# A tower of feature crosses: chunk 0's rotations picked by TensorE, its h spread by TensorE, three split slots instead of four, and a new order of the first steps

### What does this kernel compute?

```python
# ids (2048, 32); 32 tables of rows of 32 floats; O = 128, H = 64
e = stack([tbl_f[ids[:, f]] for f in range(32)], axis=1)        # (B, 32, 32): the gather

def cin(x, Ws, bs):                 # W0 (128, 32*32), W1 (128, 64*32), W2 (1, 64*32)
    h, directs = x, []
    for i, (W, b) in enumerate(zip(Ws, bs)):
        z = einsum('bhd,bmd,ohm->bod', h, x, W.reshape(O_i, H_i, 32))
        z = relu(z + b[None, :, None])
        if i < 2:
            h, direct = z[:, :64, :], z[:, 64:, :]
        else:
            direct = z
        directs.append(direct)
    return sum(concatenate(directs, axis=1), axis=-1)           # (B, 64 + 64 + 1)

h = concatenate([cin(e, ...), dense_ctx], axis=1)               # (B, 145)
h = relu(h @ W_top1 + b_top1)                                   # 512
h = relu(h @ W_top2 + b_top2)                                   # 256
y = h @ W_top3
```

### What does the change do?

Chunk 0's xrep and first five rotations no longer come from the scratch: TensorE multiplies the gathered rows by 0/1 matrices (24 matmuls, four for each of the six tiles), and ScalarE and VectorE copy the sums. Chunk 0's h is spread by two matmuls with 0/1 weights, and VectorE reads it where it is in PSUM. Layer 0 of chunk 1 moves from ahead of step 0 into it; step 0 has 12 slots. One layer-1 slot in four that were split becomes whole, so three are split. The remainder's work for a quad stands at slot 8 instead of 2, its rows are loaded chunk by chunk, and its matmuls stand at slot 9. Some other places in the order move too.

```diff
-W1_SPLIT = W1_TILES // 2
+W1_SPLIT = W1_TILES // 2 + 2
 
 AHEAD = 2
-
-STREAM = [("L1", 0, 0), ("L1", 0, 1), ("L1", 1, 0), ("L1", 1, 1), ("L0", 0, 0), ("L1", 2, 0), ("L1", 2, 1), ("L0", 1, 0),
-          ("L1", 3, 0), ("L1", 3, 1)]
+PICKS = 2 + ROT // 2
+
+LAYER1 = [("L1", u, half, 0) for u in range(ROT_PAIRS) for half in range(2)]
+STREAM = LAYER1[0:4] + [("L0", 0, 0, 2)] + LAYER1[4:6] + [("L0", 1, 0, 2)] + LAYER1[6:8]
+FIRST_STREAM = (LAYER1[0:4] + [("L0", 0, 0, 1), ("L0", 1, 0, 1)] + LAYER1[4:6] + [("L0", 0, 0, 2)] + LAYER1[6:8]
+                + [("L0", 1, 0, 2)])
 
 
 def forms_of(entry):
-    kind, u, half = entry
-    return "split" if kind == "L1" and half == 1 else "whole"
+    kind, u, half, _ = entry
+    return "split" if kind == "L1" and half == 1 and u >= 1 else "whole"
...
-AT_Z1, AT_Z0 = 3, 9
-AT_H1LO, AT_DIRECT = 5, 6
-AT_V = 6
-
-Z2_PRODUCT, Z2_SUM, Z2_OUT = (1, 0), (1, 0), (1, 4)
+AT_Z0, AT_Z1 = 3, 6
+AT_H1LO, AT_DIRECT = 7, 7
+AT_V = 7
+AT_X_MAIN = {**{(q, 9): q + AHEAD for q in range(1, NQ - AHEAD)}, (0, 6): 1, (0, 11): 2}
+AT_FIRST_Z0 = 7
+
+Z2_PRODUCT, Z2_SUM, Z2_OUT = (1, 3), (1, 5), (1, 6)
...
-XQ_AT = {1: 0, 5: 2, 9: 3}
-XQ_LATE = {1: 1}
+XQ_AT = {1: [0, 1, 2, 3, 4, 5], 2: [6, 7], 4: [8], 5: [9], 6: [10, 11], 7: [12], 8: [13], 9: [14], 10: [15]}
...
-TO_HID1, TO_HID2, TO_Y = [(13, 6), (13, 8), (14, 1), (14, 2)], (15, 3), (15, 5)
-HID1_OUT, HID2_OUT, Y_OUT = {(13, 9): (0, 1), (14, 7): (2, 3)}, (15, 6), (15, 7)
+TO_HID1, TO_HID2, TO_Y = [(13, 9), (14, 1), (14, 2), (14, 3)], (15, 3), (15, 5)
+HID1_OUT, HID2_OUT, Y_OUT = {(14, 3): (0, 1), (14, 7): (2, 3)}, (15, 6), (15, 7)
...
+        self.q = step + ahead
 
 
 def all_slots():
-    layer0, layer1 = ([k for k in STREAM if k[0] == kind] for kind in ("L0", "L1"))
-    slots = [Slot((e, forms_of(e)), step, i) for step in range(-AHEAD, 0) for i, e in enumerate(layer0)]
+    slots = [Slot(e, -1, u) for u, e in enumerate([("L0", 0, 0, 1), ("L0", 1, 0, 1)])]
     for q in range(NQ):
-        stream = STREAM if q + AHEAD < NQ else layer1
-        slots += [Slot((e, forms_of(e)), q, at) for at, e in enumerate(stream)]
+        stream = FIRST_STREAM if q == 0 else STREAM if q + AHEAD < NQ else LAYER1
+        slots += [Slot(e, q, at) for at, e in enumerate(stream)]
...
-PX_AT = {(0, 5): 2, (1, 5): 3, **{(QUAD * k - AHEAD, 2): QUAD - 1 + k for k in range(1, NK)}}
-
-
-def build(nc, table, ids, dense_ctx, w0_d, w0x_d, w1_d, w2_d, bias_d, ones_d,
+PX_AT = {(0, 5): 1, (0, 10): 2, (1, 6): 3, **{(QUAD * k - AHEAD, 8): QUAD - 1 + k for k in range(1, NK)}}
...
+        pick = P[:, P_RING - 1, :, :].rearrange("p t n -> p (t n)").rearrange("p (k n) -> p k n", n=128)
+
+        first_banks, last_banks = ps("first_banks", [128, 4, T]), ps("last_banks", [128, 4, T])
+        pz1, pV = first_banks[:, 0:2, :], first_banks[:, 2:4, :]
+        pz0, pM = last_banks[:, 0:2, :], last_banks[:, 2:4, :]
+
+        def picked(k):
+            banks, k = (first_banks, k) if k < QUAD else (last_banks, k - QUAD)
+            return banks[:, :, GATHERS * D * k:GATHERS * D * k + GATHERS * D]
+
+        def by_blocks(a):
+            return a.rearrange("p (n c) -> p n c", n=REP)
...
-            def load_xq(k):
-
+            def load_xq(q):
+
+                k, c = divmod(q, QUAD)
+                rows = slice(F * c, F * c + F)
                 if k >= XQ_RING:
                     sp.wait_ge(q_done, k - XQ_RING + 1)
-                for c in range(QUAD):
-                    sp.wait_ge(*written(QUAD * k + c))
-                sp.dma_start(XQ[:, k % XQ_RING, :], quad_rows(xs, k, 0)).then_inc(xq_loaded[k % XQ_RING], 16)
+                sp.wait_ge(*written(q))
+                sp.dma_start(XQ[rows, k % XQ_RING, :], xs[q, 0:F, :]).then_inc(xq_loaded[k % XQ_RING], 16)
                 if k >= 1:
                     if k >= 2:
                         sp.wait_ge(px_made, QUAD + k - 1)
-                    sp.dma_start(XQrot[:, :], quad_rows(xs, k, F // 2)).then_inc(xqrot_loaded, 16)
+                    sp.dma_start(XQrot[rows, :], xs[q, F // 2:F // 2 + F, :]).then_inc(xqrot_loaded, 16)
...
+            sp.dma_start(P[:, P_RING - 1, :, :].rearrange("p t n -> p (t n)"), pick_d).then_inc(pick_loaded, 16)
+            write_scratch(sp, 0, range(REP))
             load_late(0)
+            write_scratch(sp, 1, range(REP))
+            load_xrep(1)
+            load_early(1)
+            load_across(1)
             write_scratch(sp, 2, range(REP))
             load_late(1)
             load_xrep(2)
             load_early(2)
+            load_across(2)
...
+                if q == XG_RING and g == 0:
+                    pool.wait_ge(pick_done, PICKS)
...
+                if x.kind == "L1" and x.q == 0:
+                    dve.wait_ge(h_spread, x.half + 1)
+                    other = pV[:, x.half, :]
...
+            for k in range(QUAD, PICKS):
+                dve.wait_ge(pick_done, PICKS)
+                nc.vector.tensor_copy(by_blocks(xrot[:, 0, k - 1, :]), picked(k)).then_inc(copied_v, 1)
+            for x in STEPS[-1]:
+                product(x)
+            px_product(0)
+            px_low(0)
...
-            for q in range(AHEAD):
-                write_scratch(act, q, range(REP // 2, REP))
+            for k in range(QUAD):
+                act.wait_ge(pick_done, QUAD)
+                to = xrep[:, 0, :] if k == 0 else xrot[:, 0, k - 1, :]
+                nc.scalar.copy(by_blocks(to), picked(k)).then_inc(copied_a, 1)
             act.wait_ge(w1f_loaded, 16)
             nc.scalar.copy(W1hi[:, :, :], W1f[:, W1_SPLIT:W1_TILES, :]).then_inc(w_hi, 1)
+            px_high(0)
+            act.wait_ge(bias_loaded, 16)
+            z0_out(0)
             act.wait_ge(w2_loaded, 16)
             nc.scalar.copy(W2hi[:, :, :], w2).then_inc(w_hi, 1)
-            act.wait_ge(bias_loaded, 16)
-            for q in range(AHEAD):
-                px_high(q)
-                z0_out(q)
-                spread_h(q)
 
...
+                    if q < NQ - 1 and x.at == (AT_Z0 if q else AT_FIRST_Z0):
+                        z0_out(q + 1)
+                        spread_h(q + 1)
...
+            pe.wait_ge(pick_loaded, 16)
+            pe.wait_ge(*gathered(0))
+            for k in range(PICKS):
+                for n in range(REP):
+                    rows = slice(F * n, F * n + F)
+                    last = nc.tensor.matmul(picked(k)[:, n, :], pick[rows, k, :], XG[rows, 0, :], start=True, stop=True)
+                last.then_inc(pick_done, 1)
+            pe.wait_ge(copied_v, 2)
+            for x in STEPS[-1]:
+                main(x)
+            pe.wait_ge(w_lo, 1)
+            x_main(0)
+            pe.wait_ge(h_made, 1)
+            for half in range(2):
+                nc.tensor.matmul(pV[:, half, :], pick[0:H, PICKS + half, :], hT, start=True, stop=True).then_inc(h_spread, 1)
             for q in range(NQ):
                 for x in STEPS[q]:
                     main(x)
-                    if x.kind == "L0" and x.u == 1:
-                        x_main(x.q)
+                    if (q, x.at) in AT_X_MAIN:
+                        x_main(AT_X_MAIN[q, x.at])
...
+    pick = np.zeros((128, PICKS + 2, 128), np.float32)
+    for k in range(PICKS):
+        of = np.arange(128) // REP if k == 0 else m[:, k - 1]
+        for n in range(REP):
+            pick[F * n + of, k, np.arange(128)] = 1
+    for half in range(2):
+        pick[F * half + np.arange(128) // REP, PICKS + half, np.arange(128)] = 1
```

More of the change, by code:

```diff
@@ L89, in __init__ @@
     def __init__(self, entry, step, at):
-        (self.kind, self.u, self.half), maker = entry
-        self.split = maker == "split"
+        self.kind, self.u, self.half, ahead = entry
+        self.split = forms_of(entry) == "split"
         self.step, self.at = step, at
-        self.q = step + AHEAD if self.kind == "L0" else step
+        self.q = step + ahead
 def all_slots():
-    layer0, layer1 = ([k for k in STREAM if k[0] == kind] for kind in ("L0", "L1"))
-    slots = [Slot((e, forms_of(e)), step, i) for step in range(-AHEAD, 0) for i, e in enumerate(layer0)]
+    slots = [Slot(e, -1, u) for u, e in enumerate([("L0", 0, 0, 1), ("L0", 1, 0, 1)])]
     for q in range(NQ):
-        stream = STREAM if q + AHEAD < NQ else layer1
-        slots += [Slot((e, forms_of(e)), q, at) for at, e in enumerate(stream)]
+        stream = FIRST_STREAM if q == 0 else STREAM if q + AHEAD < NQ else LAYER1
+        slots += [Slot(e, q, at) for at, e in enumerate(stream)]
     part = 0
@@ L110 @@
 SLOTS = all_slots()
-STEPS = {q: [x for x in SLOTS if x.step == q] for q in range(-AHEAD, NQ)}
+STEPS = {q: [x for x in SLOTS if x.step == q] for q in range(-1, NQ)}
 PARTS = [x for x in SLOTS if x.split]
@@ L203, in build @@
         W0f, W1f = sb("W0f", [128, W0_TILES, 128]), sb("W1f", [128, W1_TILES, 128])
-        W1hi, W1lo = sb("W1hi", [128, W1_SPLIT, 128], F32R), sb("W1lo", [128, W1_SPLIT, 128], F32R)
+        split_tiles = W1_TILES - W1_SPLIT
```

(72 more changed lines are left out.)

25 lines of the change are left out of this document (5 added, 20 removed).

### What does the profiler show before the change?

The page is one execution under the profiler, slowest core; times in us unless marked ns, Lnnn a source line. Parts: engine busy times, 40 slices in busy tenths (PEclk is TensorE's granted clock), DMA queues, the critical chain, the costliest instruction groups (busy, mean ns, idle before and its releaser), DMA issues.

```text
span 373.9 us, 3065 instructions; the slowest of 8 cores (365.1 to 373.9 us)
## 1 busy us (share of the span) xinstructions
PE 320.2 (86%) x962; PEld 177.6 (48%) x962; DVE 293.0 (78%) x284; ACT 134.7 (36%) x181; POOL 100.3 (27%) x68
## 2 busy tenths in 40 slices
PE   2906729998179999999999999999999999999980
PEld 1402315554045555565455556554646564667550
DVE  2002649997099999999999999999999999699210
ACT  1010222443043443536161626262535262535220
POOL 2726218854034454695353000000000000000000
PEclk9976679999769999999999999999999999999965
DMA  6489566675643755669474725780837310300000
GB/s 183 113 213 299 167 222 187 176 142 108 189 154 105 257 146 215 200 151 261 129 200 188 229 103 188 220 273 14 288 120 205 122 48 0 59 1 0 0 0 0
DMA packets 23120, 54.92 MB, mean 147 GB/s; under 512 B 5150, under 2 KB 10928, under 8 KB 19136
## 3 DMA queue, kind: packets, MB, share of 16 engines
q1 hardware_dynamic: 15184, 42.76, 36.5%
q10 hardware_dynamic: 5872, 10.92, 10.5%
q0 software_dynamic: 2048, 1.05, 2.4%
HBM read 44.23 MB, written 2.10 MB: 124 GB/s over the span
## 4 chain that ended last, share of the span: by engine, by line
PE 37%; DVE 20%; DMA 15%; issue 13%; POOL 5%; ACT 4%; SPq 2%; ACTq 1%; DVEq 0%; POOLq 0%
PE pz L700 18%; DVE P L426 11%; DMA XQrot<-x_scratch 6%; DVE Plo L436 5%; POOL XG L393 5%; PE pz L695 4%; PE pz L691 3%; PE pz L692 3%; DMA hrep<-hT_rows 3%; DMA XG<-in_table,ids_t 2%; DMA w0x<-in_w0x 2%; DMA x_scratch<-XG 2%; DVE h L464 1%; SPq L269 1%; PE pz L709 1%
## 5 line engine op out<-in xcount | busy, mean ns | idle before, releaser
L426 DVE TENSOR_TENSOR P<-xrot,hrep 128x1024 f32<-128x1024 f32 x128 | 152.5, 1219 | 6.6 <-DMA hrep<-hT_rows 6.1
L700 PE MATMUL pz<-P,W1f 128*128 128x512 f32 x256 | 124.9, 611 | 7.4 <-DVE P L426 7.4
L393 POOL DMA_INDIRECT XG<-in_table,ids_t x64 | 100.1, 1565 | 103.1 <-DVE P L426 88.3
L555 ACT CAST Phi<-P 128x1024 fp32r<-128x1024 f32 x64 | 66.8, 1047 | 125.3 <-DVE P L426 118.0
L436 DVE TENSOR_TENSOR Plo<-P,Phi 128x1024 fp32r<-128x1024 f32 x64 | 78.0, 1219 | 4.8 <-ACT Phi L555 4.8
L691 PE MATMUL pz<-Phi,W1lo 128*128 128x512 f32 x128 | 74.5, 582 | 0.0
L700 PEld LDWEIGHTS pz<-P,W1f 128*128 128x128 f32 x256 | 48.3, 193 | 54.1 <-issue 47.8
L700 PE MATMUL pz<-P,W0f 128*128 128x512 f32 x128 | 64.9, 635 | 9.2 <-DVE P L426 9.2
L695 PE MATMUL pz<-Plo,W1hi 128*128 128x512 f32 x128 | 42.0, 410 | 14.9 <-DVE Plo L436 14.7
L426 DVE TENSOR_TENSOR P<-xrot,xrep 128x1024 f32<-128x1024 f32 x32 | 38.8, 1218 | 16.8 <-DMA xrot<-x_scratch 16.8
L692 PE MATMUL pz<-Phi,W1hi 128*128 128x512 f32 x128 | 50.6, 396 | 0.0
(11 more groups left out here) (63 smaller groups left out, 144.9 us busy)
## 6 DMA issues: line engine op xcount, KB each, us to landing
xrot<-x_scratch SPq DMA_DIRECT2D x30, 1024.0 KB, 8.2
hrep<-hT_rows ACTq DMA_DIRECT2D x32, 256.0 KB
xrep<-x_scratch SPq DMA_DIRECT2D x16, 256.0 KB
x_scratch<-XG SPq DMA_DIRECT2D x60, 32.0 KB
xrot<-x_scratch SPq DMA_DIRECT2D x2, 768.0 KB
W1f<-in_w ACTq DMA_DIRECT2D x1, 1024.0 KB
XG<-in_table,ids_t POOLq DMA_INDIRECT x64
XQ<-x_scratch SPq DMA_DIRECT2D x4, 256.0 KB
```

The lines of the kernel that those rows point to most:

```text
L393: nc.gpsimd.indirect_dma_start(XG[:, q % XG_RING, D * g:D * g + D], None, table, bass.IndirectOffsetOnAxis(ap=idx[:, n:n + 1], axis=0)).th ...
L426: nc.vector.tensor_tensor(P[:, ring % P_RING, :, :], pair, other.unsqueeze(1).broadcast_to([128, 2, T]), ALU.mult).then_inc(made, 1)
L555: nc.scalar.copy(Phi[:, (x.part - 1) % PART_RING, :, :], whole).then_inc(hi_ready, 1)
L700: last = nc.tensor.matmul(acc, full_w[:, t, :], P[:, (x.n - 1) % P_RING, t, :], start=opens and t == 0, stop=closes and t == 1)
```

### How fast was the old version?

| | before |
|---|---|
| median of 3 runs | 376.96 us |
| the profiled execution | 375.77 us; span of its slowest core 373.9 us |
| TensorE / VectorE / ScalarE / GpSimd busy, share of the span | 86% / 78% / 36% / 27% |
| TensorE and VectorE busy from 0 to 50 us | 26.3 and 10.7 us of 50 |
| the same from 80 to 100 us | 13.0 and 11.4 us of 20 |
| the same from 200 to 260 us | 59.0 and 59.8 us of 60 |
| granted clock 20 to 30, 30 to 40, 40 to 50, 50 to 60, 60 to 70 us | 0.69, 0.67, 0.79, 0.66, 1.00 |
| DMA, GB/s in 20 to 50 and 200 to 260 us | 239 to 264; 162 |

### What was expected?

Before layer 1 the kernel was taken to wait for data, bound by no engine; from there VectorE and TensorE were both full. 376.96 - 16 - 8 + 2 = 355, rounded down to 354 us, range 346 to 362.

### Faster or slower?

Change in run time: -3.9%.

The changed kernel takes 361.81 us, the median of four runs, against 376.73 us before: 15 us less, a ratio of 0.9612 (95% interval 0.9546 to 0.9679). The forecast was 354 us with a range to 362, so the direction was right and the size was too large by half: 15 us came where 23 were forecast.

A forecast was written before the change was run, and what follows sets the result against it.

The forecast's parts named there:

- the start: Time until layer 1 begins: near 29 us instead of 52.3, 23 us earlier, of which about 16 us remain after step 0.
- the hole in step 2: VectorE's 10.8 us wait for XQrot: 8 us expected back from the later remainder and loading chunk by chunk.
- the steady steps: VectorE 1.18 us less per step, TensorE 0.31 us more and the limit; in sum 2 us more over 15 steps.
- the spread: Spreading chunk 0's h ahead of layer 1's first product: about 1 us.
- A low clock: Step 0 may run partly at a low clock or wait for chunk 1's and 2's loads: 3 us.
- The picks themselves: The 24 matmuls selecting chunk 0's gathered rows: about 6 us, from 14 to 20 us.
- a neighbour of another shape: Four matmuls with weight loads of their own, 0.95 us, from which the 24 picking matmuls were put at about 6 us.
- Step 0: Two more layer-0 slots and a remainder, about 4 us, plus 3 us for low clock or waiting for chunks' loads.
- a switch: One switch fewer between whole and split slots, which lowers TensorE's extra 0.31 us per step to about 0.15 us.
- The strongest way to the other side: Chunk loads and gathers set the pace until step 2, head start lost, TensorE adds 5 us: 382 us; slower 0.03.

### Why was the prediction partly right and partly wrong?

The forecast was 354 us, with a range of 346 to 362; 361.8 were measured, 15 us less than before and not 23. Three of its terms can be held against the slowest cores of the two profiles: the start (16 us less), the hole in step 2 (8 us less) and the steady steps (2 us more). The step that failed is the start, and a fourth term came that was not in the sum, the end of the last store.

**The main cause of the gain.** Two stretches got shorter by about the same. Step 2 lost VectorE's 10.8 us wait for the rotated rows of chunks 4 to 7, whose remainder is made in one piece, and step 1 starts 9.1 us earlier (59.1 us instead of 68.2), because chunk 0 no longer goes through DRAM and its h no longer through a DMA. The first is shown by a run: with only such rows loaded chunk by chunk and this one remainder six slots later, the kernel before took 368.8 us, a ratio of 0.974, with step 2 at 18.6 to 20.5 us instead of 26.8 to 31.2. The second is read from the traces: no run made the new start by itself. All the rest of the change brings the ratio from 0.974 to 0.961, which is 5 us; by the balance of the slowest cores it is 3 us, the 9.1 us of the start less 1.6 us that the steady steps gave back and 4.5 us by which the end came later after the last store's issue.

**The start: forecast 16 us, came 9.** The step that failed is the time from the gathered rows to the first layer-1 product: it was to start near 29 us, 23 us earlier, and started at 35.6, 16.7 us earlier. It starts at 29.6 to 32.0 us on the four cores of one die, but at 35.2 to 36.0 on the other, and the slowest core counts. The terms on core 3: the first product came at 24.95 us and not 21.5, since the warm-up matmuls held TensorE until 16.7 us when the rows were there at 14.7, and since gaps of 0.5 to 1.3 us stood between single picks. Layer 0 took 2.6 us more than forecast from that product to the end of h's activation (33.6), and the spread took 2.0 us where 1 was forecast. The first four layer-0 matmuls took 6.0 us there and 3.7 on core 5. The granted clock was 0.54 in 20 to 30 us on core 3, which is mostly the level of 1.2 GHz, right after TensorE had idled between the picks and then for 2.8 us. Core 5 is the exception, with 1.00 in these 10 us: the gap-free cores 4, 6 and 7 had 0.83 and needed 5.2 to 5.4 us for the same four matmuls. A low clock was priced, but only for step 0, not for the chain ahead of it, where every microsecond counts in full.

**The picks themselves: forecast 6 us by a neighbour of another shape.** Without gaps the 24 matmuls took 1.4 us: 48 records, 0.03 us each from start to start, where the eight records of the 128-row neighbour took 0.10 each (229.84 to 230.65 us). The forecast of 6 us came out near the time of the cores with gaps (4.3 to 6.4 us) by chance, for another reason. The Trainium skill, TensorEngine Tiling (Array Packing), section Theoretical Speedup, gives up to four times for a contraction of at most 32 rows. The trace's ratio of about 3.3 stays within it, though the two matmuls also differ in their columns, 128 against 4.

**Step 0: forecast 7 us longer, came 7.5, for another reason in part.** The two slots and the remainder more were forecast at 4 us; without the wait, and with one slot made whole, step 0 grew by 2.8. The rest was forecast at 3 us, as low clock or as a wait for the chunks' rows; on the slowest core it was a wait of 4.8 us for chunk 1's h, whose DMA took 7.6 us. With chunk 1's layer 0 put two slots earlier, step 0 fell from 20.8 to 23.5 us to 18.4 to 20.9, and the kernel took 355.8 us. This chain (remainder, TensorE, activation, spread) is new in step 0 and was in the diff to be read: chunk 1 used to be done with it ahead of the step.

**The hole: forecast 8 us back, came 10.7.** The mechanism was right, and the estimate too careful. The later slot and the loads chunk by chunk together closed the hole at the old start too. With the remainder put back at its old slot in the changed kernel, only 2.1 to 4.2 us of wait came back and the kernel took 364.6 us, so the loads and the new start do at least half of it without the later slot.

**The steady steps: forecast +2 us, came +1.6, and the reason given was half of the story.** The forecast made TensorE the limit, with 0.31 us more per step less a switch. In the changed kernel itself VectorE sets the step, with a wait that the forecast did not have; TensorE is right behind. With the wait taken away, VectorE ran its shortest steps in 16.2 us instead of 17.5, TensorE was busy for 60.0 of 60 us, and 14 steps took 243.5 us instead of 244.8; with four split slots they took 240.0, so the slot made whole costs TensorE 0.25 us per step. And that a subtraction less for VectorE (1.18 us per step) brings nothing was said as if the order had stayed. The new order put ScalarE's two layer-1 activations one slot ahead of VectorE's low part of h1, and VectorE waits 1.3 us for them in each step. The subtraction that was taken away paid for this wait. With four split slots in the new order steps 1 to 13 took 248.7 us instead of 233.9, and the kernel 9 to 12 us more (373.7 us, the median); with four, and that low part one slot later, they took 231.9 and the kernel 360.1. So making a slot whole kept 9 to 12 us that the reordering would have cost, and the same, and a little more, was to be had by moving two small pieces by one slot.

The Trainium skill, Perfetto Trace Analysis, section Identifying the Most-Contended Engine, says that the share of matmul busy time is no good measure of TensorE's distance from its limit, since matmuls are pipelined. This trace agrees: TensorE stood at 59.0 of 60 us before, and at 59.4 with four split slots and the later low part, where VectorE (59.8) set the step, and at 59.5 in the changed kernel. Only the runs that changed one engine's work told the two apart.

**The strongest way to the other side** (loads and gathers set the pace, 382 us) did not happen, but it was not far on the cores that start early: on core 5 and core 7 VectorE waited 4.4 and 3.3 us in step 0 for chunk 2's rows. The slowest core had no such wait. A still earlier start would meet it.

**Not forecast: the last store.** On three of the eight cores it ended 11.6 to 13.3 us after its issue, on the others 6.4 to 8.3; before, 6.8 to 8.9. The slowest core was one of the three, which makes 4.5 us of the 8 us that are missing. The store's packets were over 1.4 us after its issue on all cores of all kernels, so the difference lies between the last packet and the report that the store is done. In the three kernels with the old start no core took over 10.4 us; in six of the seven with the new one two or three cores took 10.1 to 14.6, and in the seventh none over 7.1. Nothing that was run tells why, and whether the long ones belong to the change is open.

### What carries over to other kernels?

When two engines are both full, a change of one engine's work and a change of the order must be priced together: look for every place where an in-order engine reads what another made one slot ago, because such a wait adds to each step and does not show in busy shares. A shortened start is worth what the slowest core gets of it, and what the next serial chain (here chunk 1's h) leaves. When an activation or a low part can stand one slot later, try that first; here it cost nothing that was measured, while a split slot taken away without it hid a wait of 1.3 us per step.

### What did the runs show of the hardware?

- The 0/1 matmuls of 32 rows took 0.03 us a record on four cores, from start to start, and 128-row ones of 4 columns 0.10.
- On the four cores of one die, the same 48 records had up to 2.3 us between the starts of two neighbours: on cores 4 to 7 in the three profiled executions on one chip, and on cores 0 to 3 in the two on the other and in the changed kernel's. With pauses of 3.3 us in all between the tiles, 0.7 to 1.5 us were the longest such distances (cores 0 to 3). The cause is open.
- The last store of 64 single values landed 6.4 to 14.6 us after its issue, and its packets were over after 1.4 us each time; no trace shows a reason for the difference.
- ScalarE waiting in order for one matmul, with the activation too close behind it in the program, made every step 3 us longer (404.6 us in all).
